# A fused attention and FFN layer on eight cores: prologue orders, casts and the last of W2 rearranged

## The chip, the cores and the metric

The kernel runs on the 8 cores of one Trainium2 chip, one batch element of 2048 x 2048 on each; no core talks to another. The metric is the device time of the slowest core in microseconds. A program prints a page and answers from one profiled execution; core 7 was its slowest core, and all rows are of core 7 where nothing else is said.

## What is computed

Cut to its substance, per batch element (S = D = 2048, H = 16 heads of 128, latent 512, FFN 8192):

```python
xn = layernorm(x)
q = rope(rmsnorm(xn @ wq)); lat = xn @ w_kv_down
v = lat @ wv; k = rmsnorm(concat(rope(lat @ w_k_rope), lat @ w_k_nope))
attn = softmax(causal(q @ k.T / sqrt(128))); x = x + (attn @ v) @ wo
h = layernorm(x) @ W1.T
a = gelu(clip(round(h / 0.1), -32768, 32767) * 0.1)
out = x + a @ W2.T
```

## The kernel before

Every engine has one program, written out by hand and tied to the others by semaphores. A table made in Python, plan(), lays out the order: PROJ lists the projection tiles, PIECES says which pieces of them TensorE (PE) does in which slot, and ENDED, RED, NORM, TSLOT and T_AT say from it in which slot their followers run. Letters: L is a latent tile (64 matmuls of 128 columns), Q a query tile (16 of 512 columns), K and V key and value tiles (4 of 512), W a tile of the output projection (16). A number behind the letter is the tile of 128 tokens.

The prologue has slots -15 to -1. For each x-tile c: SyncE loads it (L534), VectorE makes its statistics (stats, L767 to L773), POOL takes a power for the root (ln_pow, L644), VectorE computes the shift (L780), ScalarE applies both (apply, L1048), PE transposes the tile in two halves into banks 0 and 1 (ln_t, L1126 and L1132), ScalarE copies out the first half (L1072; named first_half after the change) and VectorE the second (ln_copy, L785). Slot -15 does L0 to L3 in four quarters and then Q0 to Q3 likewise, following the weights as they land; slot s from -14 to -3 does ln_t(c + 1), L, Q, K and V with c = s + 18 for L and Q and c - 4 for K and V. Behind a Q or K tile, evac on ScalarE makes squares (L1062) and a bf16 copy (L1066), reduce_rope on VectorE sums the squares (L821), POOL takes the root (root, L664), and the product with it (norm) is done on VectorE for Q and on POOL (key_rope, key_norm, L653 to L672) for most K. Then PE transposes the tile into bank 7 (trans, L1211), and VectorE copies it out with the norm weight (t_out, L869 for Q, L873 for K). There is one bank 7, so each transpose waits for the copy of the one before. All transposes of a slot stand together, behind its second piece. The V tiles are copied by VectorE (v_copy, L857). Tiles go round banks 2 to 6; bank_free makes a tile wait for the evacuation of the one that had its bank. From slot -2 on, only banks 5 and 6 are used, by K12 to K15 and V12 to V15 in turn.

Slots 0 to 293 are attention. A slot has a group of scores (L1254), exp on ScalarE (L1087), two groups of probabilities times V (L1283), and pieces of the projections of the next head group (L1159, L1180, L1186) or, at the end, of the output projection (L1196, tiles 0 to 19). Scores 0 to 3 need keys K0 to K15 and Q14, Q15.

Then comes the rest of the output projection (L1367): for i = 5 to 15, four groups (dq) of 16 matmuls each, added to x in a buffer xd (wo_add, L915). After four groups the buffer is stored (x2s, L565), its statistics go over POOL (ln2_pow, L741) to apply2 (L1117) on ScalarE, and PE transposes it (ln_t2, L1353). When the store has landed and apply2 is done, the buffer is loaded again with the x-tile three further on (L557). SyncE does store, wait and load in this order for each i.

The FFN runs over four blocks tb of 512 tokens; each reads 64 weight tiles of W1 (L1387) and 64 of W2 (L1415), 512 KB in bf16 each, through a ring of 13 buffers (L580). s_w counts used tiles. The bf16 weights are made by the kernel itself: cast(k), k = 0 to 127, is one POOL DMA (L615) from HBM to HBM, 1 MB of float32 in and 512 KB of bf16 out, on the software queue; k from 64 on is W2. SyncE waits for casts in groups of eight before it loads such a tile in block 0. Before the change 16 casts stood in slots -12 to -5, 88 in every third slot of attention but for slots 200 to 225, and the last 24 in the projection stage, four behind each ln2_pow from i = 4 on.

The change touches plan, BANK, VIDX, ON_DVE, RED_LATE, TSLOT and CAST (module level, L122 to L295), sync_prog's load_x loop, gpsimd_prog, vector_prog's and scalar_prog's prologue loops, and bank_free, score, weigh and the opening of tensor_prog.

Of the kernel before, what the change touches and what calls it, by code (L numbers as in the profile page):

```python
# [127 lines left out]

SIZE = {"L": 16, "Q": 16, "K": 4, "V": 4, "W": 16}
# [3 lines left out]
def plan():  # L133
# [87 lines left out]
VIDX = {e: i for i, e in enumerate([e for e in range(len(PROJ)) if PROJ[e][0] == "V"])}  # L221
ON_DVE = [PROJ[e][0] == "Q" or (PROJ[e][1] == 0 and PROJ[e][2] in (13, 15)) for e in NT]
# [5 lines left out]
RED, RED_LATE, NORM, TSLOT = {}, {}, {}, {}  # L228
for _m, _e in enumerate(NT):
    _k, _g, _t, _s = PROJ[_e]  # L230
    if _s == -15:
        RED_LATE.setdefault(-15, []).append(_m)
        NORM.setdefault(-14, []).append(_m)
        TSLOT[_m] = -14 if _t < 2 else -13
        continue
    if _s in (-2, -1) and _t in (12, 14):
        RED_LATE.setdefault(_s, []).append(_m)
        TSLOT[_m] = {12: 0, 14: 1}[_t]
        continue
    RED.setdefault(_s + 1, []).append(_m)  # L240
    if _s <= -3:
        NORM.setdefault(_s + 1, []).append(_m)
        TSLOT[_m] = _s + 1
    elif _s < 0:
        NORM.setdefault(_s + 2 if ON_DVE[_m] else _s + 1, []).append(_m)
        TSLOT[_m] = {12: 0, 13: 1, 14: 1, 15: 2}[_t]
# [46 lines left out]
CAST_LEFT = list(range(_k, 128))  # L293

# [44 lines left out]
def build_nc():  # L339
# [111 lines left out]
    with contextlib.ExitStack() as stk:  # L451
# [53 lines left out]
        s_tk = sem("s_tk")  # L505
        s_vE = sem("s_vE")
# [25 lines left out]
        def sync_prog(sy):  # L532
# [74 lines left out]
        def gpsimd_prog(g):  # L607
# [23 lines left out]
            g.wait_ge(d_xa[1], 16)  # L631
            for p in range(4):
                load_cast(wkv[:, 4 * p:4 * p + 4, :], wkv_h[:, 4 * p:4 * p + 4, :], d_kv[p])
            for p in range(4):
                load_cast(wqa[:, 4 * p:4 * p + 4, :], wq_h[0, :, 4 * p:4 * p + 4, :], d_q0[p])
            load_cast(wk, wk_h[0], d_wk[0])
            load_cast(wv, wv_h[0], d_wv[0])
            g.memset(vt[:, :, :, 128:129], 1.0).then_inc(s_cst, 1)

            def ln_pow(k):  # L640
# [3 lines left out]
                g.tensor_tensor(rr[k % 2], ve[k % 2], half[:, 0:1], OP.pow).then_inc(s_rr, 1)  # L644

# [30 lines left out]
            for s in range(P0 - 3, END):  # L676
                c = s - P0
                if s == P0 + 1:
                    g.wait_ge(d_sm, 64)
                    g.memset(qwc[0:32, :], 1.0).then_inc(s_cst, 1)  # L680
                    g.wait_ge(s_bnd, 1)
                    g.tensor_tensor(brt, bnd, posh, OP.pow).then_inc(s_brt, 1)
# [8 lines left out]
                for m in RED_LATE.get(s, []):  # L691
                    if not ON_DVE[m]:
                        key_rope(m)
                    root(m)
                    if not ON_DVE[m]:
                        key_norm(m)
# [46 lines left out]
        def vector_prog(v):  # L743
# [192 lines left out]
            for s in range(P0 - 3, 0):  # L936
                c = s - P0
                if 0 <= c + 1 < 16:
                    ln_copy(c + 1)
                if 0 <= c + 2 < 16:  # L940
                    shift(c + 2)
                for e in ENDED.get(s - 1, []):
                    if PROJ[e][0] == "V":
                        v_copy(e)
                for m in RED.get(s, []):
                    reduce_rope(m)
                    if ON_DVE[m] and s < -1:
                        norm(m)
                if 0 <= c + 3 < 16:
                    stats(c + 3)  # L950
                if c == 0:
                    tables()
                if c == 2:
                    exp_bias()
                    v.wait_ge(s_cst, 3)
                for m in RED_LATE.get(s, []):
# [3 lines left out]
                for kind, a, b in T_AT.get(s, []):  # L960
                    t_out(kind, a, b)

            for n in range(0, END):
# [7 lines left out]
                for e in ENDED.get(n - 1, []):  # L971
                    if PROJ[e][0] == "V":
# [66 lines left out]
        def scalar_prog(s):  # L1039
# [29 lines left out]
            for c in range(-3, 18):  # L1069
                if 0 <= c + 1 < 16:  # L1070
                    s.wait_ge(s_lT, 2 * (c + 1) + 1)
                    s.activation(view(lb, (c + 1) * 2048, [[1, 1024]]), bankh[0], AF.Copy  # L1072
                                 ).then_inc(s_lEa, 1)
                if 0 <= c + 2 < 16:
                    apply(c + 2)
                for e in ENDED.get(c + P0, []):
                    if PROJ[e][0] in "LQK":
                        evac(e)
# [41 lines left out]
        def tensor_prog(t):  # L1120
# [15 lines left out]
            def bank_free(e):  # L1136
# [5 lines left out]
                elif kind == "V":  # L1142
                    t.wait_ge(s_vE, VIDX[PREV[e]] + 1)
# [82 lines left out]
            def score(n):  # L1226
# [5 lines left out]
                else:  # L1232
                    for b in (2, 3):
# [3 lines left out]
                        elif kind == "V":  # L1237
                            t.wait_ge(s_vE, VIDX[LAST_P0[b]] + 1)
# [19 lines left out]
            def weigh(h):  # L1258
# [5 lines left out]
                if h == 0:  # L1264
# [4 lines left out]
                    elif kind == "V":  # L1269
                        t.wait_ge(s_vE, VIDX[LAST_P0[4]] + 1)  # L1270
                    else:
                        t.wait_ge(s_tk, MIDX[LAST_P0[4]] + 1)
                for n4 in (2 * h, 2 * h + 1):
# [4 lines left out]
                    if hh == 0 and qq == 7:  # L1278
                        t.wait_ge(s_vE, VIDX[EIDX["V", g, kt]] + 1)
# [21 lines left out]
            ln_t(4)  # L1301
            for p in range(4):
                t.wait_ge(d_q0[p], 16)
# [8 lines left out]
            for s in range(-14, 0):  # L1312
                c = s - P0
                if c + 1 < 16:
                    ln_t(c + 1)
                ps = PIECES[s]
                for j, (e, lo, hi) in enumerate(ps):
                    piece(e, lo, hi)
                    if j == 1:
                        for kind, a, b in T_AT.get(s, []):  # L1320
                            trans(kind, a, b)
# [165 lines left out]
```

## Time and profile before

| | us |
|---|---|
| median of 3 runs | 2950.34 (2947.33 to 3068.84) |
| the profiled execution | 2948.99 |
| its span (slowest core, 7) | 2947.4 |
| spans of the other cores | 2929.0 to 2943.5 |

In the profiled span PE is busy 2769.0 us (94%), VectorE 955.6 (32%), ScalarE 689.2 (23%), POOL 411.2 (14%). On core 7 the prologue goes to 273.4 us, where the first scores begin, attention to 953.8, the rest of the output projection to 1175.0, and the FFN to the end. A stretch in which PE isn't busy, or is so at a low clock, is where time can be had; a row "idle [.. <- X]" names what ended the wait.

### The profile page before, as it was taken

To read this page: it belongs to the slowest core of one execution; us is meant where nothing else is said; L and a number is where in the kernel's file an instruction comes from. 1 tells how busy PE (TensorE), PEld (TensorE's weight loads), DVE (VectorE), ACT (ScalarE), POOL (GpSimd) and SP (SyncE) were. 2 spreads that over 40 slices of the span, in tenths; PEclk is the share of its full clock that TensorE was granted. 3 is DMA by queue.
4 is the path that set the end of the run, shared out by engine and by line. 5 is a ranking of instruction groups with operands and counts; after the bars stand their busy time and mean duration, and the time that the engine had idled before them with its cause. 6 is when DMAs were issued, how large, how long until landed. Compare 5 with 4: busy or idle time off the path is not lost.

```text
span 2947.4 us, 46109 instructions; the slowest of 8 cores (2929.0 to 2947.4 us)
## 1 busy us (share of the span) xinstructions
PE 2769.0 (94%) x16384; PEld 1430.9 (49%) x16384; DVE 955.6 (32%) x2227; ACT 689.2 (23%) x869; POOL 411.2 (14%) x717
## 2 busy tenths in 40 slices
PE   3898999999899759999999999999999999999999
PEld 3564666656565324444444444444444444444444
DVE  4564575665635224333000333000333000333000
ACT  2333665666564101211000111000111000111000
POOL 1244464554600100000000000000000000000000
PEclk9887999999999979999999999999999999999999
DMA  8285845565997986645565445565545565445562
GB/s 206 70 127 73 101 80 87 94 95 87 147 146 151 140 155 205 209 152 169 179 195 173 161 153 169 179 195 174 160 153 169 179 196 173 160 153 168 179 196 90
DMA packets 114619, 445.63 MB, mean 151 GB/s; under 512 B 13792, under 2 KB 20192, under 8 KB 106208
## 3 DMA queue, kind: packets, MB, share of 16 engines
q1 hardware_dynamic: 90432, 335.72, 36.3%
q0 software_dynamic: 14752, 90.19, 22.6%
q10 hardware_dynamic: 9216, 16.78, 1.5%
q8 instruction: 141, 2.31, 0.3%
q14 instruction: 78, 0.64, 0.1%
HBM read 499.25 MB, written 100.66 MB: 204 GB/s over the span
## 4 chain that ended last, share of the span: by engine, by line
PE 83%; DMA 6%; DVE 3%; issue 3%; POOL 2%; DVEq 2%; ACT 1%; POOLq 0%; SPq 0%; ACTq 0%
PE b L1415 15%; PE sp L1415 15%; PE b L1387 15%; PE sp L1387 15%; PE b L1159 5%; PE b L1283 3%; DMA x2s<-xd 3%; PE sp L1254 3%; PE sp L1367 3%; PE b L1196 2%; DVEq L822 1%; POOL rs L664 1%; PE b L1186 1%; DMA xd<-x 1%; PE b L1211 1%
## 5 line engine op out<-in xcount | busy, mean ns | idle before, releaser
L1100 ACT ACTIVATE act<-t 128x512 bf16<-128x512 f32 x256 | 161.0, 629 | 1382.3 <-DVE t L1019 1382.3
L1415 PE MATMUL b<-wr,act 128*128 128x512 bf16 x2048 | 443.3, 379 | 0.0
L1415 PE MATMUL sp<-wr,act 128*128 128x512 bf16 x2048 | 443.3, 379 | 0.0
L1387 PE MATMUL sp<-ln2T,wr 128*128 128x512 bf16 x2048 | 442.5, 379 | 0.0
L1387 PE MATMUL b<-ln2T,wr 128*128 128x512 bf16 x2048 | 442.4, 379 | 0.0
L1087 ACT ACTIVATE pt<-sp,nb 128x1024 bf16<-128x1024 f32 (+2 forms) x288 | 306.1, 1067 | 224.5 <-PE sp L1254 207.6
L1415 PEld LDWEIGHTS b<-wr,act 128*128 128x128 bf16 x2048 | 200.4, 98 | 241.6
L1387 PEld LDWEIGHTS b<-ln2T,wr 128*128 128x128 bf16 x2048 | 200.4, 98 | 241.6
L1415 PEld LDWEIGHTS sp<-wr,act 128*128 128x128 bf16 x2048 | 200.4, 98 | 241.6
L1387 PEld LDWEIGHTS sp<-ln2T,wr 128*128 128x128 bf16 x2048 | 200.4, 98 | 241.4
L1283 PE MATMUL b<-vt,pt 128*128 128x129 bf16 x2176 | 173.9, 221 | 13.8 <-DVE avt L897 11.8
L1283 PEld LDWEIGHTS b<-vt,pt 128*128 128x128 bf16 x2176 | 146.9, 98 | 81.4 <-issue 25.0
L664 POOL TENSOR_TENSOR rs<-se,half 128x4 f32<-128x4 f32 x128 | 140.0, 1094 | 308.7 <-DVE se L823 308.7
L1014 DVE TENSOR_SCALAR t<-b 128x512 f32<-128x512 f32 x128 | 88.6, 692 | 278.3 <-PE b L1387 278.3
L1014 DVE TENSOR_SCALAR t<-sp 128x512 f32<-128x512 f32 x128 | 88.5, 692 | 275.4 <-PE sp L1387 275.4
L1159 PE MATMUL b<-wqa,lb 128*128 128x512 bf16 x672 | 168.8, 389 | 2.7 <-DVE vt L857 2.7
L1036 DVE TENSOR_TENSOR xr<-b,xr 128x512 f32<-128x512 f32 x32 | 22.1, 692 | 418.8 <-PE b L1415 418.8
L1036 DVE TENSOR_TENSOR xr<-sp,xr 128x512 f32<-128x512 f32 x32 | 22.1, 692 | 418.8 <-PE sp L1415 418.8
L1367 PE MATMUL sp<-lb,qT 128*128 128x512 bf16 x396 | 95.8, 394 | 50.5 <-DVE xd L915 50.5
L1019 DVE TENSOR_SCALAR t<-t 128x512 f32<-128x512 f32 x256 | 109.4, 427 | 43.2 <-issue 43.0
L1254 PE MATMUL sp<-qT,kT 128*128 128x256 bf16 x768 | 120.9, 275 | 0.2
L1062 ACT ACTIVATE sqf<-b 128x512 f32<-128x512 f32 x117 | 69.8, 596 | 115.5 <-DVE ss L821 67.7
(153 smaller groups left out, 2297.6 us busy)
## 6 DMA issues: line engine op xcount, KB each, us to landing
wr<-w1b SPq DMA_DIRECT2D x256, 512.0 KB, 3.3
wr<-w2b SPq DMA_DIRECT2D x256, 512.0 KB, 3.5
w1b<-w1p POOLq DMA_DIRECT2D x64, 512.0 KB, 6.8
w2b<-w2p POOLq DMA_DIRECT2D x64, 512.0 KB, 17.6
xa<-x SPq DMA_DIRECT2D x16, 1024.0 KB, 7.4
xd<-x SPq DMA_DIRECT2D x16, 1024.0 KB, 11.9
x2s<-xd SPq DMA_DIRECT2D x16, 1024.0 KB, 8.8
xr<-x2s SPq DMA_DIRECT2D x64, 256.0 KB, 4.6
```

Of the source, the lines that this page charges most:

```text
L664: g.tensor_tensor(rs[m % 4], se[m % 4], half, OP.pow).then_inc(s_rs, 1)
L1014: v.tensor_scalar(t1[k % 2], bank[4 * (tb % 2) + fc % 4], M32, -M32, OP.add, OP.add).then_inc(s_f1a, 1)
L1019: v.tensor_scalar(t2[k % 2], t1[k % 2], 32767.0, -32768.0, OP.min, OP.max).then_inc(s_f1b, 1)
L1062: s.activation(view(sqf, 0, [[1, 512]]), bank[BANK[e]], AF.Square).then_inc(s_sqr, 1)
L1087: s.activation(pt[n % 3][:, lo:hi], pair[n % 2][:, lo:hi], AF.Exp, bias=nb, scale=ROOT_DK).then_inc(s_exp, 1)
L1100: s.activation(act[:, fc, :], t2[fc % 2], AF.Gelu_apprx_tanh, scale=0.1).then_inc(s_gel, 1)
L1159: return t.matmul(bank[BANK[e]], lb[:, tc, dc, :], (wqb if g == 1 else wqa)[:, dc, :], start=(dc == 0), stop=(dc == 15))
L1254: mm = t.matmul(o[:, p * 256:p * 256 + 256], key, q_block(4 * g + hh, 2 * qq, 2), start=True, stop=True)
L1283: mm = t.matmul(bank[4][:, qc * 129:qc * 129 + 129], pt[n % 3][:, at:at + 128], vt[:, kt, hh, :], start=(first and qc == qcs[0]), stop=(fi ...
L1367: mm = t.matmul(bank[wi % 4], q_block(h, c, 1), wo_of(dq, h), start=(h == 0), stop=(h == 15))
L1387: mm = t.matmul(bank[4 * (tb % 2) + fc % 4], wt[:, dc * 128:(dc + 1) * 128], ln2T[:, dc, (3 - tb) * 512:(4 - tb) * 512], start=(dc == 0), ...
L1415: return t.matmul(bank[b0 + tcl], act[:, fc, tcl * 128:(tcl + 1) * 128], wt[:, fs * 512:(fs + 1) * 512], start=(fc == 0), stop=(fc == 63))
```

## The change

The orders of all engines in the prologue are changed. The diff, cut:

```diff
+P0_KEYS = {c: ([c - 4] if c < 13 else [2 * c - 17, 2 * c - 16]) for c in range(4, 16)}
     for c in range(4, 16):
...
-        add_piece(c - 18, "K", 0, c - 4, 0, 4, 4)
+        for t in P0_KEYS[c]:
+            add_piece(c - 18, "K", 0, t, 0, 4, 4)
         add_piece(c - 18, "V", 0, c - 4, 0, 4, 4)
-    for t in (12, 14):
-        for kind in "KV":
-            for j in range(2):
-                add_piece(-2 if t == 12 else -1, kind, 0, t + j, 0, 4, 4)
+    add_piece(-2, "K", 0, 15, 0, 4, 4)
+    for t in range(12, 16):
+        add_piece(-2 if t < 14 else -1, "V", 0, t, 0, 4, 4)
...
-    if _s >= -2:
+    if _s >= 0:
         BANK.append(5 + _att % 2)
...
-ON_DVE = [PROJ[e][0] == "Q" or (PROJ[e][1] == 0 and PROJ[e][2] in (13, 15)) for e in NT]
+ON_DVE = [PROJ[e][0] == "Q" or (PROJ[e][1] == 0 and PROJ[e][2] in (10, 12, 14)) for e in NT]
...
-for _s in range(-12, -4):
+for _s in range(-13, -3):
     for _ in range(2):
...
-for _s in range(1, NSLOT, 3):
-    if not 200 <= _s < 226:
+for _s in range(1, 270):
+    if (_s % 8 in (1, 4, 6) and _s < 194) or (_s >= 222 and _s % 6 == 0):
...
# sync_prog, before load_x(c)
+                if c == 6:
+                    sy.wait_ge(d_q0[3], 16)
# gpsimd_prog: load orders
-            g.wait_ge(d_xa[1], 16)
+            ln_pow(0)
             for p in range(4):
                 load_cast(wkv[:, 4 * p:4 * p + 4, :], wkv_h[:, 4 * p:4 * p + 4, :], d_kv[p])
+            ln_pow(1)
...
+            ln_pow(4)
+            ln_pow(5)
+            for m in RED_LATE[:2]:
+                root(m)
+            ln_pow(6)
+            for m in RED_LATE[2:]:
+                root(m)
+            for s in range(-14, END):
...
-            left = list(CAST_LEFT)
             for i in range(NLN, 16):
                 ln2_pow(g, i)
-                for _ in range(4):
-                    if left:
-                        cast(left.pop(0))
-            for k in left:
+            for j, k in enumerate(CAST_LEFT):
+                g.wait_ge(s_w, 2 + 3 * j)
                 cast(k)
# vector_prog
+            for k in range(4):
+                stats(k)
+                shift(k)
+                if k >= 1:
+                    ln_copy(k - 1)
+            ln_copy(3)
+            tables()
+            exp_bias()
+            stats(4)
+            shift(4)
+            ln_copy(4)
+            stats(5)
+            shift(5)
+            v.wait_ge(s_cst, 3)
+            for m in RED_LATE[:2]:
+                reduce_rope(m)
+                norm(m)
+            ln_copy(5)
+            stats(6)
+            for m in RED_LATE[2:]:
+                reduce_rope(m)
+                norm(m)
+            for s in range(-14, 0):
                 c = s - P0
+                if c + 2 < 16:
                     shift(c + 2)
                 for m in RED.get(s, []):
                     reduce_rope(m)
                     if ON_DVE[m]:
                         norm(m)
+                if 5 < c + 1 < 16:
+                    ln_copy(c + 1)
+                evs = T_AT.get(s, [])
+                for kind, a, b in evs[:1]:
+                    t_out(kind, a, b)
+                if c + 3 < 16:
+                    stats(c + 3)
+                for kind, a, b in evs[1:]:
                     t_out(kind, a, b)
# scalar_prog: evac also copies V
+                elif kind == "V":
+                    s.activation(vt[:, t, :, 0:128],
+                                 view(bank[BANK[e]], 0, [[128, 4], [1, 128]]), AF.Copy
+                                 ).then_inc(s_vA, 1)
+            apply(0)
+            for k in range(4):
+                apply(k + 1)
+                first_half(k)
+            for e in ENDED[-15][:4]:
+                evac(e)
+            first_half(4)
+            apply(5)
+            for e in ENDED[-15][4:]:
+                evac(e)
+            for c in range(4, 18):
+                for j, e in enumerate(ENDED.get(c + P0, [])):
+                    evac(e)
+                    if j == 0 and c + 1 < 16:
+                        first_half(c + 1)
+                        if c + 2 < 16:
+                            apply(c + 2)
# tensor_prog
-            for c in range(4):
-                t.wait_ge(s_lEa, c + 1)
-                t.wait_ge(s_lEb, c + 1)
             for p in range(4):
                 t.wait_ge(d_kv[p], 16)
                 for c in range(4):
+                    if p == 0:
+                        t.wait_ge(s_lEa, c + 1)
+                        t.wait_ge(s_lEb, c + 1)
...
-            ln_t(4)
             for p in range(4):
+                if p == 3:
+                    ln_t(4)
...
                 for j, (e, lo, hi) in enumerate(ps):
                     piece(e, lo, hi)
-                    if j == 1:
-                        for kind, a, b in T_AT.get(s, []):
-                            trans(kind, a, b)
+                    if j == 0 and c + 1 < 16:
+                        ln_t(c + 1)
+                    if j < len(evs):
+                        trans(*evs[j])
```

By the tables, slots -5, -4 and -3 now have two K tiles (K9 and K10, K11 and K12, K13 and K14), slot -2 has K15, V12, V13, and slot -1 has V14, V15, all on banks 2 to 6. There are 20 casts in slots -13 to -4, 73 in slots 1 to 193, 8 from slot 222 to 264, and 27 in the FFN.

## Rows read from the trace of the kernel before

**Rows 1.** Windows of busy time: us, busy (instructions) per engine, PEclk, DMA share, GB/s

```profile
107.30:243.60 136.30, 123.44 (x1115) 82.84 (x1113) 80.83 (x199) 53.63 (x69) 63.56 (x106) 0.81 0.65 103
243.60:273.40 29.80, 22.66 (x137) 11.35 (x136) 15.68 (x39) 8.20 (x15) 16.93 (x30) 0.74 0.43 62
273.40:953.80 680.40, 631.53 (x5521) 414.62 (x5520) 401.86 (x1145) 409.53 (x485) 294.89 (x493) 0.99 0.71 108
953.80:1175.00 221.20, 167.72 (x881) 79.56 (x880) 79.00 (x143) 23.03 (x11) 17.98 (x35) 0.88 0.85 170
...
1460.00:2947.00 1487.00, 1484.17 (x6877) 672.64 (x6875) 256.38 (x444) 120.78 (x192) 0.00 (x0) 1.00 0.53 169
```

**Rows 2.** Groups of instructions, PE, 953.8 to 1175: busy, mean ns, idle before

```profile
L1367 PE MATMUL sp<-lb,qT 128*128 128x512 bf16 x396 | 95.8, 394 | 50.5 <-DVE xd L915 50.5
...
L1353 PE MATMUL b<-ident,lnd 128*128 128x128 bf16 x176 | 11.6, 219 | 3.0 <-ACT lnd L1117 3.0
```

**Rows 3.** DMA issues: 1000 to 1100 (two), 1100 to 1175, 300 to 500, whole page

```profile
xd<-x SPq DMA_DIRECT2D x3, 1024.0 KB, 28.8
x2s<-xd SPq DMA_DIRECT2D x3, 1024.0 KB, 30.5
...
xd<-x SPq DMA_DIRECT2D x5, 1024.0 KB, 6.7
...
w1b<-w1p POOLq DMA_DIRECT2D x28, 512.0 KB, 5.7
...
w2b<-w2p POOLq DMA_DIRECT2D x64, 512.0 KB, 17.6
```

**Rows 4.** DMA queues, 1000 to 1100 us: packets, MB, share of 16 engines

```profile
q0 software_dynamic: 532, 8.59, 73.5%
q1 hardware_dynamic: 875, 6.38, 21.5%
```

**Rows 5.** Timeline of VectorE, ScalarE and PE, 46 to 72: start, us, [idle before]

```profile
46.20 2.47 DVE L767 BATCH_NORM_STATS2 bn<-xa 128x6 f32<-128x512 f32 x4 [6.67 <-DMA xa<-x]
...
50.89 2.09 ACT L1048 ACTIVATE lna<-xa,nm,rr 128x2048 bf16<-128x2048 f32 x1 [6.74 <-DVE nm L780]
...
50.20 3.57 PE L1152 MATMUL sp<-lb,wkv 128*128 128x128 bf16 x32 [6.31 <-DVE lb L785]
...
71.93 2.69 PE L1159 MATMUL sp<-wqa,lb 128*128 128x512 bf16 x8 [2.87 <-ACT latT L1055]
```

**Rows 6.** Timeline of all engines, 88 to 125 us

```profile
91.87 0.60 ACT L1062 ACTIVATE sqf<-b 128x512 f32<-128x512 f32 x1 [1.99 <-DVE ss L821]
...
101.32 0.48 DVE L869 TENSOR_SCALAR qT<-b,qwc 128x512 bf16<-128x512 bf16 x1
...
124.67 3.74 PE L1152 MATMUL sp<-lb,wkv 128*128 128x128 bf16 x64
```

**Rows 7.** Timeline of PE, 188 to 244 us: two steady slots' ends

```profile
191.73 4.37 PE L1152 MATMUL sp<-lb,wkv 128*128 128x128 bf16 x64
...
201.41 0.42 PE L1211 MATMUL b<-ident,tok 128*128 128x128 bf16 x4 [0.85 <-DVE qT L869]
...
204.89 4.37 PE L1152 MATMUL sp<-lb,wkv 128*128 128x128 bf16 x64
...
243.61 4.38 PE L1152 MATMUL b<-lb,wkv 128*128 128x128 bf16 x64
```

**Rows 8.** Timeline of PE on core 0

```profile
172.35 0.58 PE L1211 MATMUL b<-ident,tok 128*128 128x128 bf16 x4 [2.26 <-DVE qT L869]
...
229.44 3.74 PE L1152 MATMUL b<-lb,wkv 128*128 128x128 bf16 x64
...
240.06 3.74 PE L1152 MATMUL b<-lb,wkv 128*128 128x128 bf16 x64
```

**Rows 9.** Timeline of PE, 263 to 279 us

```profile
263.87 0.58 PE L1211 MATMUL b<-ident,tok 128*128 128x128 bf16 x4 [2.88 <-POOL tok L672]
...
278.57 0.42 PE L1211 MATMUL b<-ident,tok 128*128 128x128 bf16 x4 [1.11 <-DVE kT L873]
```

More of the change, by code:

```diff
@@ L220 @@
 MIDX = {e: m for m, e in enumerate(NT)}
-VIDX = {e: i for i, e in enumerate([e for e in range(len(PROJ)) if PROJ[e][0] == "V"])}
-ON_DVE = [PROJ[e][0] == "Q" or (PROJ[e][1] == 0 and PROJ[e][2] in (13, 15)) for e in NT]
+V_EARLY = [e for e in range(len(PROJ)) if PROJ[e][0] == "V" and PROJ[e][3] < 0]
+V_LATE = [e for e in range(len(PROJ)) if PROJ[e][0] == "V" and PROJ[e][3] >= 0]
+VIDX = {e: i for i, e in enumerate(V_EARLY)}
+VIDX.update({e: i for i, e in enumerate(V_LATE)})
+ON_DVE = [PROJ[e][0] == "Q" or (PROJ[e][1] == 0 and PROJ[e][2] in (10, 12, 14)) for e in NT]
 RANK = []
@@ L231 @@
     if _s == -15:
-        RED_LATE.setdefault(-15, []).append(_m)
-        NORM.setdefault(-14, []).append(_m)
+        RED_LATE.append(_m)
         TSLOT[_m] = -14 if _t < 2 else -13
         continue
[L236 to L239, printed above, removed]
     RED.setdefault(_s + 1, []).append(_m)
[L241 to L246, printed above, removed]
+    if _s < 0:
+        TSLOT[_m] = {13: -2, 14: -1, 15: 1}.get(_t, _s + 1) if _k == "K" else _s + 1
     else:
@@ L630, in gpsimd_prog @@
                             base=0, channel_multiplier=-1).then_inc(s_cst, 1)
-            g.wait_ge(d_xa[1], 16)
[L632 to L638, printed above, removed]
             def ln_pow(k):
@@ L644, in ln_pow @@
                 g.tensor_tensor(rr[k % 2], ve[k % 2], half[:, 0:1], OP.pow).then_inc(s_rr, 1)
+            ln_pow(0)
+            for p in range(4):
+                load_cast(wkv[:, 4 * p:4 * p + 4, :], wkv_h[:, 4 * p:4 * p + 4, :], d_kv[p])
+            ln_pow(1)
+            for p in range(4):
+                load_cast(wqa[:, 4 * p:4 * p + 4, :], wq_h[0, :, 4 * p:4 * p + 4, :], d_q0[p])
+            ln_pow(2)
+            load_cast(wk, wk_h[0], d_wk[0])
+            load_cast(wv, wv_h[0], d_wv[0])
+            ln_pow(3)
+            g.memset(vt[:, :, :, 128:129], 1.0).then_inc(s_cst, 1)
             def key_rope(m):
@@ L674, in key_norm @@
                                 ).then_inc(s_ng, 1)
-            for s in range(P0 - 3, END):
-                c = s - P0
[L678 to L682, printed above, removed]
+            g.wait_ge(d_sm, 64)
+            g.memset(qwc[0:32, :], 1.0).then_inc(s_cst, 1)
+            g.wait_ge(s_bnd, 1)
+            g.tensor_tensor(brt, bnd, posh, OP.pow).then_inc(s_brt, 1)
+            ln_pow(4)
[6 more added lines that the diff above has]
+            for s in range(-14, END):
+                c = s - P0
                 for m in RED.get(s, []):
@@ L690, in gpsimd_prog @@
                     ln_pow(c + 3)
[L691 to L696, printed above, removed]
                 if s == -4:
@@ L934, in shift2 @@
                                        OP.mult, OP.mult).then_inc(s_n2, 1)
-            for s in range(P0 - 3, 0):
+            for k in range(4):
[21 more added lines that the diff above has]
+            for s in range(-14, 0):
                 c = s - P0
-                if 0 <= c + 1 < 16:
-                    ln_copy(c + 1)
-                if 0 <= c + 2 < 16:
+                if c + 2 < 16:
                     shift(c + 2)
-                for e in ENDED.get(s - 1, []):
-                    if PROJ[e][0] == "V":
-                        v_copy(e)
                 for m in RED.get(s, []):
[L946 to L956, printed above, removed]
                     reduce_rope(m)
@@ L971, in vector_prog @@
                 for e in ENDED.get(n - 1, []):
-                    if PROJ[e][0] == "V":
+                    if PROJ[e][0] == "V" and PROJ[e][3] >= 0:
                         v_copy(e)
@@ L1067, in evac, with first_half @@
                                  ).then_inc(s_tk, 1)
[L1069 to L1078, printed above, removed]
+            def first_half(k):
+                s.wait_ge(s_lT, 2 * k + 1)
+                s.activation(view(lb, k * 2048, [[1, 1024]]), bankh[0], AF.Copy
+                             ).then_inc(s_lEa, 1)
+            apply(0)
[15 more added lines that the diff above has]
+                            apply(c + 2)
             s.wait_ge(s_nb, 1)
@@ L1142, in bank_free @@
                 elif kind == "V":
-                    t.wait_ge(s_vE, VIDX[PREV[e]] + 1)
+                    t.wait_ge(s_vA if slot < 0 else s_vE, VIDX[PREV[e]] + 1)
                 elif kind == "W":
@@ L1278, in weigh @@
                     if hh == 0 and qq == 7:
-                        t.wait_ge(s_vE, VIDX[EIDX["V", g, kt]] + 1)
+                        t.wait_ge(s_vA if g == 0 else s_vE, VIDX[EIDX["V", g, kt]] + 1)
                     qcs = (1,) if half_only(n4) else (0, 1)
@@ L1313, in tensor_prog @@
                 c = s - P0
-                if c + 1 < 16:
-                    ln_t(c + 1)
-                ps = PIECES[s]
+                ps, evs = PIECES[s], T_AT.get(s, [])
                 for j, (e, lo, hi) in enumerate(ps):
                     piece(e, lo, hi)
-                    if j == 1:
-                        for kind, a, b in T_AT.get(s, []):
-                            trans(kind, a, b)
+                    if j == 0 and c + 1 < 16:
+                        ln_t(c + 1)
+                    if j < len(evs):
+                        trans(*evs[j])
+                assert len(evs) <= len(ps)
             for n in range(0, END):
```

8 lines of the change are left out of this document (5 added, 3 removed).

## The prediction

> **What bounds the kernel now.** I read the page first, then the windows of busy time by stage, then, for the two stages in which TensorE (PE) is not full, who waited for whom, the timeline and the DMA issues. The windows of the slowest core, 7, which divide the span, come first: the FFN (from 1175 us; the window from 1460 on stands for it) has PE busy to 99.8% at granted clock 1.00, at 1487.00 / 6877 = 216 ns a matmul; nothing but fewer matmuls would shorten it. Attention (273.4 to 953.8) has PE busy 631.53 of 680.40. The output projection outside attention (953.8 to 1175.0) has 167.72 of 221.20, and the prologue's steady part 123.44 of 136.30 at clock 0.81, its tail 22.66 of 29.80 [rows 1]. The change works on the last three.
>
> In the projection stage PE stood 50.5 us before L1367, released by VectorE's xd additions, and 3.0 us before the transposes of L1353 [rows 2]. VectorE had nothing to add to: one load of xd took 28.8 us to land and a store x2s 30.5 between 1000 and 1100 us, but a load 6.7 between 1100 and 1175, when no cast was left [rows 3]. So the bound of this stage is DMA, and what fills it is the software queue: 73.5% of the 16 engines, against 21.5% for the queue that carries x2s and xd [rows 4]. Those are the casts of W2, four after each ln2_pow, 24 in all.
>
> **The change part by part.**
>
> *The last casts leave the projection stage.* PE's work there is 44 groups of 16 matmuls (i = 5 to 15, four dq): 704 x 0.216 = 152 us, and 11 times 16 short transposes, about 0.9 us each (a quarter of the columns): 10 us. With the 3.0 of L1353 kept, 165 us stand against 221.2: 56 us: the 50.5 of waits, and the restarts at the low clock behind them. What is late next? A tile takes 14.7 us; a buffer's store waits for its own tile, the load for the store, and the load is used two tiles and one group later, 33 us. Even at 12 us for a store and as much for a load, nearly twice the 6.7 of a load without casts [rows 3], this is hidden. I take 56, bounds 50 and 58. This needs a software queue that is empty at 954: from slot 222 on there are 8 casts instead of 21, six slots apart, so no backlog enters.
>
> *27 casts enter the FFN*, the first when two weight tiles are used up, then one per three tiles (3 x 16 x 0.216 = 10.4 us), and SyncE needs the last group only at tile 107, the last cast being issued at 80. POOL has nothing else to do. The question is DMA. In the crowded stretch the hardware queue held the engines 21.5 us for 6.38 MB, 3.4 us a MB, the software queue 73.5 us for 8.59 MB, 8.6 us a MB [rows 4]. Three tiles of 0.524 MB and one cast (0.524 MB written) make 5.3 + 4.5 = 9.8 us of 10.4. It fits, just, with a ring of 13 tiles (45 us) as a buffer. I take 2 us lost, with 0 and 63 as ends (63: each cast costs here the 56 / 24 = 2.3 us that it costs now).
>
> The row says that a load landed four times later beside casts. The Trainium skill, "DMA: Bandwidth & Descriptors", section "Queues, rings and completion order", says that each DMA engine goes round its queues packet by packet; by it a 4 KB weight packet waits for a whole cast packet each time, which speaks against this part of the change. By that rule alone the loads crawl while a cast is in flight and catch up between casts; with a cast always in flight they would stand, which is the last rival.
>
> *Denser casts in attention*: 73 in slots 1 to 193 instead of 65, each landing in 5.7 us [rows 3] while 2.7 slots of 2.4 us, 6.4 us, pass. No other DMA is urgent there, and issuing costs POOL about 0.5 us. 0, bounds -3 and +3.
>
> *Start of the prologue.* VectorE's copy of x-tile 3 stood behind stats(4), which began at 46.20 when x-tile 4 landed; PE began L at 50.20 [rows 5]. The copy now precedes stats(4), but on ScalarE first_half(3) now stands behind apply(4), which needs stats(4) through POOL and shift. Behind apply(4), which began at 50.89 and took 2.09 [rows 5], that copy adds 1.0: 54.0, less 0.7 because the wkv loads, which x-tile 4's load follows, are issued that much earlier. So PE can do 48 matmuls ahead and has to stop until about 53.4. L then ends 0.8 us later than before. Then bank_free for Q no longer waits for first_half(4) and apply(5) ahead of the latent copies: the 2.87 us before L1159 and the cold restart behind it go [rows 5], 4 us. But it isn't kept: apply(5) is now ahead of the four Q evacuations, and it waits for stats(5), which follows ln_copy(4): L ends at 67.9, three quarters of Q take 10.4, the transposes 0.9, the copy 0.7, stats 3.1, POOL and shift 0.8, so apply(5) runs from 84 to 86.1. The four evacuations and their norms are one chain, 3.1 us a tile [rows 6] and 13.4 in all, as before, and now stats(6) and ln_copy(5), 3.8, lie among them. The first copy out of the transposes comes at about 103.4 instead of 101.32 [rows 6]. So L5 starts at 108 where it started at 107.3: -0.8, bounds -5 and +4.
>
> *Slot -13* (L5 to L6) was 17.4 us (107.3 to 124.67 [rows 6]), since four transposes in a row each waited for VectorE. They are now spread behind the pieces: a normal slot and two more transposes, 12.9. Together with the line above: 4 us.
>
> *Steady slots.* On core 7 a slot is 204.89 - 191.73 = 13.16 us, of which 0.85 is the second transpose's wait for the first one's copy out; without it 12.31 [rows 7]. Now a piece of 3.5 us or more lies between the two, so this wait goes. Is another engine slower? VectorE is busy 80.83 us in ten slots, 8.1 each, and loses the V copy; with drains and its waits for POOL's pow I estimate 10.4 us round its longest loop (stats, ln_pow, two cast issues, root, norm, key reduction, ln_copy, copy out). ScalarE has 5.4 [rows 1] and gains one copy of a shape that takes 0.60 [rows 6]. PE at clock 0.81 stays the bound. Nine slots (L6 to L15) are 9 x 12.31, plus two more K pieces and a transpose moved ahead (2.4): 113.2 against 243.61 - 124.67 = 118.9. 5.7 us.
> On core 0 the transpose waited 2.26 us in a middle slot, but its last one, with a shorter wait, was down to 240.06 - 229.44 = 10.6 us [rows 8]. If density holds every core at 2.4 GHz, slots of 10.6 give 9 x 1.7 = 15 us more. I take the slow core's own rows, since the slowest core counts.
>
> For a dense prologue the Trainium skill, "TensorE: Matmul & The Clock Gate", Part 1, has all cores of a die at 13/16 of the clock once three are busy. That is the 0.81 of rows 1 and would leave the sum as it is; but core 7 had 1.00 through the FFN, with all cores at the same work, so the trace doesn't bear the rule out, and the full clock stays a rival.
>
> *Tail.* From L15 to the first score: 29.8 us, PE busy 22.7 [rows 1], with waits such as 2.88 for POOL's key norm [rows 9], because K12 to K15 shared two banks with V12 to V15. Now L15, Q15, three K, five V and seven transposes are 18.8 us of PE; VectorE's chain behind Q15's last matmul, at 8.9 us (3.1 + 0.6 for Q15, an estimated 1 for K13, 3.1 for K14, 1 for two copies), lets the last transpose start at 18.7 and V15 follow: by estimate 21.5. Gain 8.3, bounds 4 and 11. In slots 0 to 3, two waits of 1.1 us for copies of kT [rows 9]: 2 us.
>
> If ScalarE's in-order V copies hold up Q evacuations, up to 0.6 us a slot comes back; all gains gone is the rival below. Prologue: 4 + 5.7 + 8.3 + 2 = 20 us.
>
> **The sum.** 56 + 20 - 2 = 74 us. The profiled execution took 2948.99 us (1.6 over its span of 2947.4), and the median is 1.35 above it. 2948.99 - 74 = 2875, as a median 2876; I say 2875, 2.5% below 2950.34.
>
> **The rivals.**
> A. *The prologue runs at 2.4 GHz.* For: core 0's last slots. Against: core 7, with the shorter waits, was the one at 0.81. 2875 - 15 = 2860.
> B. *The prologue gives nothing.* The new orders replace the wait for VectorE by one for ScalarE (apply waits for shift ahead of four evacuations; V copies ahead of the next Q). For: the start, where I already find this. Against: ScalarE is idle over half of each slot. 2875 + 20 = 2895.
> C. *The stall moves with the casts.* 27 x 2.3 = 63 us in the FFN: 2875 - 2 + 63 = 2936. For: 9.8 of 10.4 us of DMA time. Against: the ring of 13; xd had two or three buffers and a store and load in series.
> D. *The casts close the DMA to the FFN: slower.* A cast's median time to land over the page is 17.6 us for w2b [rows 3]. If weight loads stand for as long, three tiles take 17.6 + 5.3 = 22.9 us instead of 10.4: 27 x 12.5 = 338, less 45 of ring, 293 lost: about 3166. It decides the sign from a hold of 7.8 us per cast on (27 x 2.7 = 74). For: the four-fold landings. Against: each cast waits for three used tiles, so casts don't pile up as they did, and alone they land in 5.7 us.
>
> **How the numbers follow.** The forecast has 0.61, A 0.13, B 0.11, C 0.12, D 0.03. About 2% is what a measurement tells apart here; 2% is 2891. Faster by over 2%: the forecast except its upper end, 0.58, A, and a few of B: 0.74. Within 2%: the rest of the forecast and B, and C: 0.23. Slower: D, 0.03. The range goes from A with a good tail, 2850, to B with 10 us of C, 2905; it leaves out most of C and D. The likeliest case's own range is 2862 to 2892.
>
> **What would show it.** The wait of PE for xd before L1367 gone and the stage 165 us; landings of xd under 10 us. Casts between 1100 and 1400 with PE still busy throughout; waits of L1387 for wr would show C or D. First score near 253 us; in the steady slots no wait of L1211 for qT; L1152 starts 12.3 (or 10.6) apart; PE starting L early, stopping, and going on at about 53.4. I am wrong if PE waits in the FFN, or if the prologue's new waits sit on ScalarE.

## The result and the profile after

The changed kernel takes 2867.27 us (2866.64 to 2870.6), 0.9726 of the kernel before with a 95% interval of 0.9698 to 0.9755: 2.7% less. In some executions the cores of one die run at a lower clock and take longer (here one of four, 2960.23 us, with which the median is 2868.93), so ratios and medians leave these out, and of a_vdve only cores 0 to 3, on the other die, are used. The slowest core in the profiled execution is core 4, with a span of 2865.1 us where core 7 had 2947.4.

These are the windows of core 4 by stage, with the columns of [rows 1]: attention, the projection stage, the part of the FFN with casts, its rest, the steady slots (L5 to L15) and the tail.

```profile
256.90:930.90 674.00, 628.89 (x5510) 414.15 (x5509) 399.69 (x1131) 410.79 (x486) 288.22 (x483) 0.99 0.62 104
930.90:1092.70 161.80, 161.80 (x882) 78.74 (x881) 80.40 (x143) 23.02 (x11) 6.05 (x11) 1.00 0.42 151
1092.70:1400.00 307.30, 307.30 (x1437) 139.81 (x1436) 77.53 (x139) 43.70 (x66) 14.06 (x28) 1.00 0.94 223
1400.00:2865.00 1465.00, 1461.83 (x6773) 662.50 (x6771) 256.30 (x444) 120.96 (x192) 0.00 (x0) 1.00 0.53 169
107.50:231.20 123.70, 109.35 (x1142) 76.13 (x1141) 79.42 (x202) 60.92 (x82) 67.29 (x112) 0.94 0.85 132
231.20:256.90 25.70, 18.16 (x138) 10.15 (x137) 15.93 (x41) 9.16 (x18) 16.13 (x26) 0.87 0.63 102
```

Against [rows 1] the projection stage has no idle left: PE is busy 161.80 of 161.80 us at clock 1.00, 59.4 less than 221.20. The FFN is 1772.4 us in both, although its first part now runs at a DMA share of 0.94. Its queues and issues there (1095 to 1370 us), to set beside [rows 4]:

```profile
q1 hardware_dynamic: 13246, 46.54, 57.9%
q0 software_dynamic: 823, 13.63, 37.4%
...
w2b<-w2p POOLq DMA_DIRECT2D x26, 512.0 KB, 9.7
```

Both queues together hold the engines 95% of the time, and PE waits for none of it.
Attention is 6.4 us shorter, and its start moved from 273.4 to 256.9. 59.4 + 6.4 + 16.5 = 82.3, the whole difference of the two spans. Single cores differ by several us in the prologue and attention, so from here on I use means over the eight:

| | first scores | attention | projection | FFN |
|---|---|---|---|---|
| before | 269.7 | 676.9 | 219.1 | 1772.4 |
| after | 252.5 | 672.3 | 161.8 | 1772.4 |

Attention's 4.6 us are all gained at its very start: ScalarE's fifth group of exp begins 14.9 us after the first scores before the change and 10.4 us after them with it, and the distance hardly grows from there. The prologue, divided at the first matmul of L5, L6 and L15, with two of the experiments below (means over the eight cores):

| | start to L5 | slot -13 (L5 to L6) | L6 to L15 | L15 to the first scores |
|---|---|---|---|---|
| before | 106.0 | 17.1 | 118.2 | 28.5 |
| after | 107.6 | 11.5 | 107.5 | 25.9 |
| a_bunch | 106.7 | 17.7 | 108.8 | 25.2 |
| a_xcast | 106.9 | 11.4 | 97.9 | 26.1 |

The DMA issues of the projection stage, to set beside [rows 3]:

```profile
x2s<-xd SPq DMA_DIRECT2D x11, 1024.0 KB, 3.9
xd<-x SPq DMA_DIRECT2D x9, 1024.0 KB, 5.5
```

A load lands in 5.5 us instead of 28.8, a store in 3.9 instead of 30.5. In the prologue the timeline of PE shows what replaced the waits of [rows 5 to 7]:

```profile
33.73 1.26 PE L1181 MATMUL b<-lb,wkv 128*128 128x128 bf16 x16
54.61 1.86 PE L1181 MATMUL b<-lb,wkv 128*128 128x128 bf16 x16 [19.63 <-ACT lb L1088]
...
103.75 0.58 PE L1240 MATMUL b<-ident,tok 128*128 128x128 bf16 x4 [9.61 <-DVE qT L869]
...
107.54 4.55 PE L1181 MATMUL b<-lb,wkv 128*128 128x128 bf16 x64
...
119.45 3.73 PE L1181 MATMUL sp<-lb,wkv 128*128 128x128 bf16 x64
...
129.54 3.74 PE L1181 MATMUL sp<-lb,wkv 128*128 128x128 bf16 x64
...
146.83 0.71 PE L1161 MATMUL sp<-ident,lna 128*128 128x128 bf16 x5 [2.85 <-issue]
...
200.41 0.58 PE L1240 MATMUL b<-ident,tok 128*128 128x128 bf16 x4 [11.13 <-DVE tok L848]
...
251.81 0.58 PE L1240 MATMUL b<-ident,tok 128*128 128x128 bf16 x4 [4.93 <-DVE qT L869]
```

From the L1181 row at 119.45 to the one at 129.54 is a steady slot of 10.09 us, where core 7 had 13.16 [rows 7]. No transpose in it waits. But there is a stop of 19.6 us at the start, and one of 11.1 us at 200. VectorE's timeline and the chain of waits of core 4 name the second:

```profile
192.51 2.47 DVE L767 BATCH_NORM_STATS2 bn<-xa 128x6 f32<-128x512 f32 x4 [12.13 <-DMA xa<-x]
```

```profile
171.86 20.55 DMA xa<-x
192.51 0.69 DVE bn L767
```

The load of x-tile 14 took 20.55 us to land beside casts, and VectorE, standing before its statistics, had the norms and copies of the next slot behind it. Between those rows PE also stopped for 2.85 us at 146.83, with no releaser that the profile shows ("issue").

### The profile page after: what moved, and what is told of

Same layout as the page of the kernel before. It is cut to its first block, busy times and chain, and to the rows that moved or that the text cites. A ratio compares the mean times of both kernels' runs of the same rounds, so it can differ in the third digit from the quotient of the medians.

```text
span 2865.1 us, 46135 instructions; the slowest of 8 cores (2851.1 to 2865.1 us)
## 1 busy us (share of the span) xinstructions
PE 2739.6 (96%) x16384; PEld 1420.8 (50%) x16384; DVE 953.9 (33%) x2217; ACT 698.9 (24%) x885; POOL 409.0 (14%) x711
## 4 chain that ended last, share of the span: by engine, by line
PE 88%; POOL 3%; DVE 2%; issue 2%; DMA 2%; DVEq 1%; ACT 1%; POOLq 0%; ACTq 0%; SPq 0%
PE b L1445 15%; PE sp L1445 15%; PE b L1417 15%; PE sp L1417 15%; PE b L1188 6%; PE sp L1397 5%; PE b L1312 3%; PE sp L1283 3%; PE b L1225 2%; POOL rs L667 1%; DMA xa<-x 1%; PE b L1181 1%; PE b L1240 1%; PE b L1215 1%; DVEq L822 1%
## 5 line engine op out<-in xcount | busy, mean ns | idle before, releaser
L1312 PE MATMUL b<-vt,pt 128*128 128x129 bf16 x2176 | 174.0, 221 | 11.4 <-DVE avt L897 11.2
L1188 PE MATMUL b<-wqa,lb 128*128 128x512 bf16 x640 | 157.6, 382 | 3.6 <-DVE vt L857 3.5
L1240 PE MATMUL b<-ident,tok 128*128 128x128 bf16 x512 | 51.2, 224 | 46.8 <-DVE tok L848 22.6
L821 DVE TENSOR_REDUCE ss<-sqf 128x4 f32<-128x512 f32 x128 | 86.7, 678 | 22.7 <-ACT sqf L1079 22.3
```

The costliest lines, as they stand in the source:

```text
L821: v.tensor_reduce(ss[m % 4], sqf, axis=AX, op=OP.add).then_inc(s_sq, 1)
L1188: return t.matmul(bank[BANK[e]], lb[:, tc, dc, :], (wqb if g == 1 else wqa)[:, dc, :], start=(dc == 0), stop=(dc == 15))
L1312: mm = t.matmul(bank[4][:, qc * 129:qc * 129 + 129], pt[n % 3][:, at:at + 128], vt[:, kt, hh, :], start=(first and qc == qcs[0]), stop=(fi ...
```

## The experiments

Two theories of the whole were open after this. Mine: two independent parts, DMA time freed in the projection stage and shorter slots in the prologue. The rival: they act through each other, the earlier or denser prologue and the moved casts. The first four kernels divide the change.

**b_casts: the kernel before with the new cast schedule alone.**

```diff
-for _s in range(-12, -4):
+for _s in range(-13, -3):
...
-                for _ in range(4):
-                    if left:
-                        cast(left.pop(0))
+            for j, k in enumerate(CAST_LEFT):
+                g.wait_ge(s_w, 2 + 3 * j)
+                cast(k)
```

> The kernel before with the new cast schedule alone. Theory 1 (the casts of W2 took the DMA engines from xd and x2s): the projection stage falls from 221 to 162 us, the FFN stays at 1772, the prologue stays near 273, total -58 us, ratio 0.980. Theory 2 (the new prologue's earlier start also helps the projection stage): the stage stays over 170 us and the total falls by under 45 us. Attention, which fell by 6 us with the whole change: if the casts' schedule did that, it is 674 us here, if the prologue did, 680.

Ratio 0.9785 (0.9762 to 0.9809), median 2885.5 us. Projection 161.8 us on every core, FFN 1772.5, first scores 269.2, attention 676.4. The cores' mean span falls by 58.4 us, as theory 1 has it, and the schedule did nothing for attention. VectorE waits for no x-tile after L6 here: the denser casts alone make no load late.

**a_oldcasts: the changed kernel with the old cast schedule**, the same edit the other way.

> The changed kernel with the old cast schedule, so the prologue's new orders alone. Theory 1: the projection stage is back at 219 us, total 59 us above the changed kernel, ratio to before 0.993. Prologue: first scores near 255 us; if it is the twenty casts from slot -13 to -4 that slow it, it ends some us earlier with sixteen that stop at slot -5, with a shorter wait for x-tile 14.

Ratio 0.9917 (0.9898 to 0.9937), median 2923.26 us. Projection 222.2 us, first scores 249.8, attention 673.0. So attention's 4 us are the prologue's. The scores start 2.7 us earlier than with the new schedule, 2.2 of them between L6 and L15. The casts are the only difference, but through which wait they cost this isn't shown: the one for x-tile 14 is hardly shorter, 7.6 us in the cores' mean against 8.2, so that part of the expectation missed. 0.9785 x 0.9917 = 0.9704, within the interval of the whole. In mean spans the parts give 58.4 + 20.9 = 79.3 us and the whole 79.2: the parts add.

**b_pace: the kernel before, its last 24 casts paced into the FFN, the rest of the schedule kept.**

```diff
-                for _ in range(4):
-                    if left:
-                        cast(left.pop(0))
+            for j, k in enumerate(CAST_LEFT):
+                g.wait_ge(s_w, 2 + 3 * j)
+                cast(k)
```

> The kernel before with its last 24 casts paced into the FFN and nothing else. Its attention keeps a cast in every third slot to the end. If the 24 casts behind ln2_pow are the whole cause, the projection stage is 162 us as in the full change; if the backlog from late attention counts too, it is 165 to 185. Attention stays at 677 to 680.

Projection 161.8 us on all cores, FFN 1772.4, attention 676.1, span 2885.0. The casts behind ln2_pow are the whole cause of the stage's loss; the thinner schedule late in attention is worth nothing, though I had made it a condition.

**a_bunch: all transposes of a slot together again.**

```diff
-                    if j < len(evs):
-                        trans(*evs[j])
+                    if j == 1:
+                        for ev in evs:
+                            trans(*ev)
```

> The changed kernel, but TensorE does all transposes of a slot together behind the second piece again. Theory S (the spread transposes are what took VectorE's copy from TensorE's path): each of the steady slots is 0.9 to 2.3 us longer than 10.1, slot -13 4 us longer, first scores 12 to 20 us later. Rival (the reordered queues of VectorE and ScalarE did it): slots stay within 1.0 us of 10.1 and the scores start at most 8 us later.

PE's timeline in a steady slot of core 4:

```profile
134.37 3.74 PE L1181 MATMUL sp<-lb,wkv 128*128 128x128 bf16 x64
...
143.53 0.38 PE L1240 MATMUL b<-ident,tok 128*128 128x128 bf16 x4 [0.85 <-DVE qT L869]
...
145.65 2.56 PE L1181 MATMUL b<-lb,wkv 128*128 128x128 bf16 x43
```

The wait of 0.85 us is back, a slot is 11.28 us, and slot -13 is 17.1 instead of 11.9. That would be 5 + 7 x 1.2 = 13 us, as theory S has it, but the first scores are at 258.4, only 5.9 us later, as the rival had it. By the table above nearly all of the loss is in slot -13 (6.2 us); from L6 to L15 it is 1.3 us. There the longer slots give back two things: VectorE waits 2.7 us for x-tile 14 instead of 12.1 on core 4, and PE's stops with no releaser, 2.9 to 4.3 us a core in the changed kernel's second to fourth steady slots, are gone on all eight cores.

The run also divides the cause of the shorter slots. PE's waits for VectorE's copy from L6 to L15, in the kernel before (core 0) and here (core 4):

```profile
PE b L1211 <- DVE qT L869: 15.6, 7, 2.3
```

```profile
PE b L1240 <- DVE qT L869: 6.0, 7, 0.9
```

With the transposes together as before, the rest of the new orders brings the 15.6 us down to 6.0 (waits for POOL's key norm, not counted here, are 1.2 and 3.9); spreading the transposes takes the last 6.0. So in the steady slots the rival explains the larger part, and slot -13 is theory S's.

**a_vdve: the V copies of the prologue on VectorE.**

```diff
+                for e in ENDED.get(s - 1, []):
+                    if PROJ[e][0] == "V":
+                        v.wait_ge(s_pj, e + 1)
+                        v.tensor_copy(vt[:, PROJ[e][2], :, 0:128],
+                                      view(bank[BANK[e]], 0, [[128, 4], [1, 128]])
+                                      ).then_inc(s_vA, 1)
```

> The changed kernel with the V copies of the prologue on VectorE again, ahead of each slot's reductions. Theory: VectorE's loop is the second longest at 10.4 us; with 0.7 us more it passes TensorE's 10.1, so slots become 10.5 to 11 us and the scores start 4 to 8 us later. Rival: VectorE has room, slots stay at 10.1, the scores start within 2 us of the changed kernel's.

Cores 0 to 3 have steady slots of 10.1 to 10.5 us, so VectorE has more room there than I thought. But their scores start at 261.0 in the mean, 8.2 us after the changed kernel's on the same cores (252.8). The place is the end: L14 to L15 takes 14.4 to 16.0 us instead of 11.8 to 12.0, 3.0 in the mean, where a second key tile's rope and norm are VectorE's, and from L15 to the first scores 30.2 instead of 25.9. Moving the V copies pays there, 7 of the 8 us, and hardly in the slots before.

**a_fh3: x-tile 3 copied before x-tile 4 is applied.**

```diff
-            for k in range(4):
+            for k in range(3):
                 apply(k + 1)
                 first_half(k)
+            first_half(3)
+            apply(4)
```

> The changed kernel, ScalarE copies x-tile 3's first half before it applies x-tile 4. Theory: the 19.6 us stop of TensorE after 48 latent matmuls goes, the latent tiles follow the landing of wkv (about 35 us) and end 12 to 16 us earlier; but the first Q quarters then wait for wqa, and stats(5), (6) and the evacuations of Q0 to Q3 follow earlier too, so the scores start 8 to 14 us earlier. Rival: x-tile 4 and the chain behind Q0 to Q3 hold the rest, and the scores start at most 3 us earlier.

PE's timeline on core 2:

```profile
43.73 1.95 PE L1183 MATMUL b<-lb,wkv 128*128 128x128 bf16 x32
45.51 1.03 PE L1190 MATMUL b<-wqa,lb 128*128 128x512 bf16 x4
53.54 3.57 PE L1190 MATMUL sp<-wqa,lb 128*128 128x512 bf16 x8 [7.00 <-ACT latT L1068]
```

The latent tiles run without a stop and end at 45.5 instead of near 68; then the latent evacuations stand behind apply(4), which still waits for x-tile 4: 7.0 us. First scores at 239.0, 13.5 us earlier; slowest span 2851.7. A good third of the 22 us gained at the latent tiles is lost again behind them.

**a_xcast: ten casts moved from slots -8 to -4 into attention.**

```diff
-for _s in range(-13, -3):
+for _s in range(-13, -8):
...
 for _s in range(1, 270):
+    if _s % 18 == 0 and _s < 190:
+        CAST.setdefault(_s, []).append(_k)
+        _k += 1
```

> The changed kernel with ten casts moved from slots -8 to -4 into attention. Theory: the 20 us landing of x-tile 14 came from casts beside it; without them it lands in 6 us, TensorE's 11 us wait in slot -6 or -5 goes, and the scores start 9 to 12 us earlier. Rival: the tile is late because only two buffers are left from c = 12 on and its load is issued late; then it lands fast but the wait stays over 5 us.

First scores at 242.4, 10.1 us earlier, 9.6 of them between L6 and L15. The DMA issues of 150 to 200 us on core 4, first here, then in the changed kernel:

```profile
xa<-x SPq DMA_DIRECT2D x2, 1024.0 KB, 6.4
```

```profile
xa<-x SPq DMA_DIRECT2D x2, 1024.0 KB, 17.3
```

Both VectorE's wait for x and PE's of 11.1 us are gone, with the two buffers unchanged, so the rival falls. With b_casts, where neither wait was there either, the late load needs both: casts beside it and slots of 10 us. Attention is 3.0 us longer (675.3); ten more casts there are the only difference, through which of their effects wasn't tried.

**a_burst, a_p2, a_p1: the FFN's casts faster.** The wait ahead of cast j becomes s_w >= 2, 2 + 2 j and 2 + j:

```diff
-                g.wait_ge(s_w, 2 + 3 * j)
+                g.wait_ge(s_w, 2)
```

> The changed kernel with the 27 casts released at once behind the second weight tile of the FFN. Theory C of the prediction (weight loads suffer beside casts as xd did): 27 casts at 4.5 us fill the software queue for 120 to 150 us, weight loads get 30 to 60 GB/s of the 151 they need, and TensorE stalls for 60 to 100 us. Rival: the ring and the many loads in flight hold the rate, and it stalls under 10 us.

> The changed kernel with its 27 FFN casts one per two weight tiles instead of one per three. Accounting of the prediction (1.8 us of DMA a load, 4.5 a cast): two loads and a cast want 8.0 us of 6.9, 29 us short over 27 casts, of which the ring holds up to 45, so 0 to 10 us lost. Rival (a load waits for a cast packet each time, so what counts is the time a cast is in flight): already here 20 us or more.

> The same, one cast per weight tile. Accounting: 6.3 us wanted of 3.46, 76 us short over 27 casts, the ring holds up to 45, so 30 to 76 us lost, growing with each cast. Rival (only the burst's fixed queue matters): as the burst, about 100 us.

| one cast per | FFN, mean of cores | lost | of it PE idle | clock, first 310 us | short by the accounting |
|---|---|---|---|---|---|
| 3 tiles (the change) | 1772.4 | 0 | 0 | 1.00 | 0 |
| 2 tiles | 1793.9 | 21.5 | 17.4 | 0.99 | 29 |
| 1 tile | 1844.7 | 72.3 | 58.8 | 0.90 | 76 |
| all at once | 1875.5 | 103.1 | 89.5 | 0.85 | |

Who waited for whom in the FFN, PE, for 2 tiles (core 3), 1 tile (core 1) and all at once (core 0):

```profile
PE sp L1417 <- DMA wr<-w1b: 17.1, 14, 2.0
```

```profile
PE sp L1417 <- DMA wr<-w1b: 59.1, 8, 15.1
```

```profile
PE sp L1417 <- DMA wr<-w1b: 90.7, 6, 19.8
```

and the DMA of the burst, 1095 to 1240 us:

```profile
q0 software_dynamic: 848, 14.16, 83.3%
q1 hardware_dynamic: 1486, 5.96, 16.7%
...
w2b<-w2p POOLq DMA_DIRECT2D x27, 512.0 KB, 52.6
```

While the software queue is hardly ever empty, the hardware queue moves 5.96 MB in 145 us, 41 GB/s of the 151 that the FFN eats. Casts cost 0.833 x 145 / 14.16 = 8.5 us a MB, as in [rows 4]. The shortage by the accounting comes near the loss at one and at two tiles, within 8 us, but partly by chance. PE stood idle for 17.4 and 58.8 us, so 12 and 17 us of the shortage were held by the ring, not 45; the other 4 and 14 us of the loss are matmuls at a lower granted clock, which the accounting hasn't. Its 0 to 10 us at two tiles was wrong, and the rival's "20 us or more" was right in number; but at three tiles a cast is in flight for 9.7 us of 10.4 and nothing is lost, so time in flight is not what counts. By estimate the burst's loss is bounded by the queue itself, 27 x 4.5 = 121 us, less what the loads got meanwhile.

**c_best and c_ffn: both repairs.** c_best joins a_fh3 and a_xcast. c_ffn puts the ten casts into the FFN instead, 37 at one per two tiles.

```diff
-                g.wait_ge(s_w, 2 + 3 * j)
+                g.wait_ge(s_w, 2 + 2 * j)
```

> The changed kernel with both repairs: ScalarE copies x-tile 3 before it applies x-tile 4, and ten casts moved from slots -8 to -4 into attention. If the two act on different waits (the start, 13.5 us, and x-tile 14, 10 us), they add: scores at 229 us, attention 675 us, median 2843 to 2848, ratio to before 0.965. If the earlier start is taken back by a load that is then later relative to its user, scores at 235 or later and median over 2850.

> As the first of this call, but the ten casts go into the FFN, 37 in all, one per two weight tiles. If one per two tiles costs nothing, attention is 672 instead of 675 us and the median is 3 us under the first of this call. If it costs the 1.1 us per cast of the accounting beyond the ring, up to 40 us are lost in the FFN.

c_best: median 2846.35 us, ratio to before 0.9649 (0.9627 to 0.9671), first scores 229.8, attention 675.6. The two repairs add: 252.5 - 13.5 - 10.1 = 228.9. c_ffn: median 2882.58, ratio 0.9804 (0.9725 to 0.9882), so the gain that is left is about 2%; first scores 228.7, attention 671.3, but the FFN 1812.0. It gains 4.3 us in attention and loses 39.6 in the FFN. That is 37 x 1.1 in number, but not in kind: PE idles 31.3 us, 17.7 of them before W1 tiles, and 11.6 at the first W2 tiles, a wait that a_p2 hasn't (10.4 us of it in one stop on core 4). Why it comes there was not tried.

## Why the prediction was right or wrong

*The casts leave the projection stage*: right in the mechanism; the size, 59.4 us (57.3 in the mean of the cores), lies above the 56 that stood and on these two cores above the bound of 58. The 3.0 us of waits for apply2 that I kept went too. The condition on an empty queue at 954 was needless (b_pace). Its mechanism is shown both ways, by b_casts and a_oldcasts.

*The casts in the FFN*: 0 us where I took 2, and the accounting of 9.8 us in 10.4 stands: share 0.94, and losses at one cast per two tiles, where it has 8.0 us in 6.9. What failed is the buffer. I counted on 45 us of ring; it gave 12 us at one cast per two tiles and 17 at one per tile. I didn't trace why; an explanation that fits, not shown, is that a ring holds only what spare DMA time has put into it, and at 0.94 and above there is little. With this the margin that I ascribed to the change is smaller: by the accounting 6% are left to full DMA, and no pace between one cast per three tiles and one per two was tried.

The Trainium skill ("DMA: Bandwidth & Descriptors", "Queues, rings and completion order": an engine goes round its queues packet by packet) was cited for the last rival. The burst agrees in direction: in the 145 us above the loads' queue moved 1486 packets of 4.0 KB in the mean and the casts' queue 848 of 16.7 KB, so the small packets got 16.7% of the engines' time; it doesn't show them taking turns one for one. Rival D's sign needed a hold of 7.8 us per cast; even all at once the casts cost 3.8 each. Rival C, 63 us in the FFN, comes about at one cast per tile.

*Denser casts in attention*: 0, right for the schedule as it is (b_casts 676.4 against 676.9 in the kernel before).

*Start and slot -13*: right. PE stopped after 48 matmuls and went on at 54.61 (53.4 predicted), L5 began at 107.54 (108), L6 at 119.45 (120.9). In the cores' mean L5 begins 1.6 us later than before and slot -13 is 5.6 us shorter, together 4.0 (4 predicted). That this stop was avoidable by one exchange on ScalarE, worth 13.5 us, I had in hand and didn't say.

*Steady slots*: this step failed, in two errors that nearly cancel. I had 113.2 us from L6 to L15, and core 4 took 231.18 - 119.45 = 111.7. The sentence that failed is "PE at clock 0.81 stays the bound", with nothing charged for the prologue's DMA.

First, the clock. I took the 0.81 of core 7, the slowest core. The same window of the kernel before on core 0 and then on core 7 shows that it was the odd one:

```profile
123.00:225.00 102.00, 86.37 (x845) 57.38 (x843) 63.51 (x158) 43.34 (x54) 49.53 (x83) 0.92 0.77 115
```

```profile
123.00:225.00 102.00, 94.83 (x876) 64.98 (x875) 64.70 (x160) 43.18 (x54) 48.99 (x83) 0.81 0.73 115
```

Cores 0 to 5 had 0.91 to 0.93, and only 6 and 7 had 0.81; in b_casts, with the same prologue orders, all eight had 0.89 to 0.93. Yet L6 to L15 took 117.0 to 118.5 us on the six cores and 118.7 and 118.9 on the two: with a faster PE the wait for VectorE's copy was longer (15.6 us in all on core 0, 8.8 on core 7). So that wait, and not PE's clock, held the slots of most cores, and once it was gone the slots without a stop took 10.1 us on all eight: rival A's case, and still under its 10.6. VectorE's loop, which I estimated at 10.4, isn't a bound there. A window of the changed kernel's steady slots on core 4:

```profile
154.40:184.60 30.20, 30.20 (x337) 21.77 (x336) 19.80 (x51) 18.35 (x24) 18.06 (x30) 1.00 0.98 128
```

PE is busy 30.20 of 30.20 us at 2.4 GHz. The Trainium skill's 13/16 for dense matmuls on three or more cores of a die ("TensorE: Matmul & The Clock Gate", Part 1) agrees neither with this window nor with the FFN's 1.00; only the 0.81 of cores 6 and 7 before is near it. Nine slots of 10.1 us are 20 us less than the nine of 12.31 that I had.

Second, new waits took most of it back. The same shorter slots left x-tile 14, which has one of only two buffers and so is loaded late, too little time beside two casts a slot: PE stood 11.1 us on core 4 (3.5 to 11.1 by core) and its slot was 13.4 us longer. I had priced the prologue's DMA at nothing, although its DMA share stood in [rows 1] at 0.65 for slots of 13.2 us; it is 0.98 in the window above. That step, "Is another engine slower?", asked the engines and not the queue. a_xcast shows it by taking it away. The stop of 2.85 us at 146.83 made another slot 4.6 us longer, and the second key tiles cost 2.8 us where I had 2.4 with the transpose. In sum 9 x 10.1 + 13.4 + 4.6 + 2.8 = 111.7.

*Tail*: 25.7 us where I had 21.5 (29.8 before), a gain of 4.1, just inside the bounds of 4 and 11. PE's 18.2 us of work is near the 18.8 that I had, but three transposes waited 7.5 us for VectorE, 4.9 the longest, where my sum leaves 2.7. VectorE came to Q15 10.7 us behind L15, not at 8.9, and its copies stood behind the norm of K14. *Slots 0 to 3*: I took 2 us; the runs show 4.6, 3.9 in a_oldcasts with the new orders alone, and nearly all of it within the first five groups of exp.

The prologue's sum of 20 us came as 17.2 in first scores and 4.6 in attention, mean of cores; the whole 74 as 82.3 by the slowest cores' spans and 79.2 in the mean. So the total came near while one step in it didn't hold, and for the steady slots that is luck: 20 us less for the clock, 18 more for stops that I had not foreseen.

## What to carry to other kernels

Price a background transfer in engine time, so many us of all DMA engines per transfer, and add it to the stream's own for each stage in which it may run. At a sum of 0.94 of the time it was free here; at 1.16 and 1.82 PE idled for 60% and 77% of what was missing, and the lower clock behind its stops cost some of the rest again, while a ring of 13 buffers held 12 to 17 us. And when a stage becomes denser, ask the same of the queues as of the engines: the load that was in time for a 13 us slot isn't for one of 10.

## What the runs showed that I had not expected

The denser prologue didn't lower PE's granted clock: from 123 to 225 us the eight cores have 0.93 to 0.98, and 1.00 where no wait broke the slots, against 0.91 to 0.93 on six cores and 0.81 on two before. All eight cores now have slots of 10.1 us.

Near the same place of each core with the new prologue (at 146.83 on core 4, above) PE stood for 1.0 to 3.4 us with nothing that the profile shows as its releaser, and on six of the eight a second time one slot later, for 0.9 to 2.9. In b_casts and the kernel before there is no such stop, and in a_bunch, which differs from the changed kernel only in where the transposes stand, there is none on any core either. So the stops come with the spread transposes or with the denser PE that they allow; what PE waited for was not tried.
